# Layers 2 and 3 of a four-layer convolution stack: half-step inverse transform, and layer 3's strips multiplied in high and low parts

## The edit

- The inverse transform is done in the half-step form that layer 1's refinement already uses: 8 tiles of 8 channels in place of 16 of 4. The spectrum is loaded into S without the zero-filled diagonal O; columns are 16 products of 32 output rows for a tile (`inverse_pairs`), rows are six products with 64 rows of weights into a PSUM of two banks (`inverse_row_halves`). VectorE multiplies the result by `place` into D, and GpSimd adds D to X.
- Six of layer 3's strips of the sample before now stand between the inverse's tiles (strip n - 2 after the rows of tile n).
- A strip GW is rounded by ScalarE to GWH, GpSimd subtracts to give GWL (rings of two), and TensorE does nine products on rounded parts in place of three in full precision. The bands are split in the same way once.
- X is held in 10 slots of 16 channels in place of two whole samples; the order of the channel groups is (0, 2, 1, 3); group 3's result of sample b - 2 is added in step b.

```diff
-        O = sb("s_o", [P, P, C])
+        X = sb("s_x", [P, SLOTS, GC, W])
+        S = [sb(f"s_s{s}", [P, F, HALF_C]) for s in range(2)]
+        D = sb("s_d", [P, RING_D, 2 * CT * W])
+        GWH = sb("s_gwh", [P, RING_W, GC, QP], F32R)
+        GWL = sb("s_gwl", [P, RING_W, GC, QP], F32R)
+    RING_Z, RING_D, RING_W = 2, 2, 2
+    LAG = 2
+    FIRST = NI - LAG
...
 # ScalarE
+            def high_part(b, u):
+                g, w = strip_of(u)
+                act.wait_ge(gw_in[w], 16 * GROUPS * b + 16 * g + 16)
+                wait(act, conv3_done, UNITS * b + (u + 1 - RING_W))
+                act.activation(GWH[:, u % RING_W, :, :], GW[:, w, :, :], ACT.Copy).then_inc(gwh_done, 1)
...
+                for q in range(NI):
+                    if before and q >= LAG:
+                        high_part(b - 1, q - LAG)
                     if here:
+                        act.wait_ge(icols_done, NI * b + (q + 1))
+                        act.activation(ZH[:, q % RING_Z, :], pZ[q % 2][:, :], ACT.Copy).then_inc(zh_out, 1)
+                    if before:
+                        by_phase(b - 1, 1 - s, 1 + q // 4, range(2 * (q % 4), 2 * (q % 4) + 2))
...
 # GpSimd
+            def low_strip(b, u):
+                pool.wait_ge(gwh_done, UNITS * b + (u + 1))
+                _, w = strip_of(u)
+                pool.tensor_tensor(GWL[:, u % RING_W, :, :], GW[:, w, :, :], GWH[:, u % RING_W, :, :],
+                                   ALU.subtract).then_inc(gwl_done, 1)
+            def tile_sum(b, n):
+                if n % 4 == 0:
+                    pool.wait_ge(x_in[b % 3][n // 4], 64 * (b // 3) + 64)
+                pool.wait_ge(prod_done, NI * b + (n + 1))
+                x = pairs(b, n)
+                pool.tensor_tensor(x, x, D[:, n % RING_D, :].rearrange("p (h n) -> p h n", h=2), ALU.add)\
+                    .then_inc(x_sum[2], 1)
...
+                for n in range(NI):
+                    if before and n >= LAG:
+                        low_strip(b - 1, n - LAG)
+                    if here:
+                        tile_sum(b, n)
+                    if b > 1 and n == 2:
+                        result(b - 2, 3, ALL)
...
                 if before:
-                    result(b - 1, 1 - s, 0, ALL)
+                    for u in range(FIRST, MID):
+                        low_strip(b - 1, u)
+                        if u - FIRST < GC // CT:
+                            result(b - 1, 0, range(u - FIRST, u - FIRST + 1))
...
+                    for u in range(MID, UNITS):
+                        low_strip(b - 1, u)
+                        if u > MID:
+                            result(b - 1, 2, range(u - MID - 1, u - MID))
...
 # TensorE
             def convolve3(b, units):
                 for u in units:
-                    pe.wait_ge(gw_in[strip_of(u)[1]], 16 * GROUPS * b + 16 * (u // NW) + 16)
+                    pe.wait_ge(gwl_done, UNITS * b + (u + 1))
                     wait(pe, ow_done, UNITS * b + max(u - 2, 0))
                     for quad in range(3):
-                        ins = pe.matmul(pC[u % 3][:, :], B3[:, kind, quad, :],
-                                        GW[:, strip_of(u)[1], :, quad:quad + QUADS],
-                                        start=(quad == 0), stop=(quad == 2))
+                        for k, (w, g) in enumerate(((B3H, GWH), (B3H, GWL), (B3L, GWH))):
+                            ins = pe.matmul(pC[u % 3][:, :], w[:, kind, quad, :],
+                                            g[:, u % RING_W, :, quad:quad + QUADS],
+                                            start=(quad == 0 and k == 0), stop=(quad == 2 and k == 2))
...
+            def rows(b, n):
+                pe.wait_ge(zl_out, NI * b + (n + 1))
+                if n >= 1:
+                    pe.wait_ge(prod_done, NI * b + n)
+                elif b > 0:
+                    pe.wait_ge(x_sum[3], NT * b)
+                inverse_row_halves(pe, pR, ZH[:, n % RING_Z, :], ZL[:, n % RING_Z, :], inv_parts).then_inc(irows_done, 1)
             def body(b, s, here, before):
+                for n in range(NI):
+                    if here:
+                        rows(b, n)
+                    if before and n >= LAG:
+                        convolve3(b - 1, range(n - LAG, n - LAG + 1))
+                    if here and n + 2 < NI:
+                        columns(b, n + 2)
...
 # VectorE
+            def product(b, n):
+                dve.wait_ge(irows_done, NI * b + (n + 1))
+                if n >= RING_D:
+                    dve.wait_ge(x_sum[2], NI * b + (n + 1 - RING_D))
+                dve.tensor_tensor(D[:, n % RING_D, :].rearrange("p (c w) -> p c w", w=W),
+                                  pR[:, :].rearrange("p (c w) -> p c w", w=W),
+                                  place[:, :].unsqueeze(1).to_broadcast([P, 2 * CT, W]), ALU.mult).then_inc(prod_done, 1)
...
+                    low_columns(b, 0)
+                for n in range(NI):
+                    if here:
+                        if n + 1 < NI:
+                            low_columns(b, n + 1)
+                        product(b, n)
+                    if before and n >= LAG:
+                        taken(b - 1, range(n - LAG, n - LAG + 1))
+                    if here and n >= 2:
+                        pair_statistics(b, n - 2)
```

More of the change, by code:

```diff
@@ L1062, in _ @@
                     mix.spread(dve, HM, q + 2)
[L1065 to L1077, removed]
 def inverse_pairs(pe, psum, S, basis, t):
@@ L1423 @@
 GROUPS = C // GC
+ORDER = (0, 2, 1, 3)
+SLOTS = 10
 def strip_of(u):
@@ L1501, in layers2_and_3 @@
         small = sb("s_small", [P, 2])
-        inv_cols = sb("s_icols", [P, W])
+        inv_cols = sb("s_icols", [P, 4, W])
         inv_rows = sb("s_irows", [P, P])
+        place = sb("s_place", [P, W])
         inv_parts = sb("s_iparts", [P, 2, P], F32R)
@@ L1508, in layers2_and_3 @@
         pZ = [pb(f"s_pz{i}") for i in range(2)]
-        pA = [pb(f"s_pa{i}") for i in range(2)]
+        pR = ctx.enter_context(nc.psum_tensor("s_pa", [P, 2 * 512], F32))
+        pA = [pR[:, 512 * i:512 * i + 512] for i in range(2)]
         pC = [pb(f"s_pc{i}") for i in range(3)]
@@ L1521, in layers2_and_3 @@
         b_lo = sem("s_b_lo")
-        x_in = [[sem(f"s_x_in{s}{h}") for h in range(2)] for s in range(2)]
-        o_in = sem("s_o_in")
+        x_in = [[sem(f"s_x_in{s}{h}") for h in range(2)] for s in range(3)]
+        s_in = [sem(f"s_s_in{s}") for s in range(2)]
         icols_done = sem("s_icols_done")
@@ L1550, in layers2_and_3, with slot, channels, tile_of @@
         BANDS = 72 * 16
-        def tile_of(s, q):
-            return X[:, s, CT * q:CT * q + CT, :].rearrange("p c w -> p (c w)")
+        INV_BASES = half_step_bases(nc, "s", ("inv_cols", "inv_rows", "place_factor"))
+        def slot(b, g):
+            return (GROUPS * b + g) % SLOTS
+        def channels(b, g, c, n):
+            return X[:, slot(b, g), c:c + n, :]
+        def tile_of(b, q):
+            return channels(b, q // 4, CT * (q % 4), CT).rearrange("p c w -> p (c w)")
+        def pairs(b, n):
+            at = slot(b, 2 * (n // 4))
+            return X[:, at:at + 2, CT * (n % 4):CT * (n % 4) + CT, :].rearrange("p h c w -> p h (c w)")
         def last(b):
             return b == B - 1
+        def by_phase_out(bands):
+            return bands.rearrange("p a k m -> p (a k) m").rearrange("p k (f o) -> p k o f", f=PHASES)
+        def by_phase_in(bands):
+            return bands[:, :, :, :].rearrange("p a k m -> p (a k) m").rearrange("p k (o f) -> p k o f", f=PHASES)
         @block.sync
         def _(sp):
-            for dst, src in ((inv_cols[:, :], t.inv_cols), (inv_rows[:, :], t.inv_rows)):
+            for dst, src in zip((inv_cols[:, :, :], inv_rows[:, :], place[:, :]), INV_BASES):
                 sp.dma_start(dst, src).then_inc(bases_in, 16)
-            sp.wait_ge(cleared, 1)
-            sp.wait_ge(pool_cleared, 1)
-            load_diagonal(sp, O, t.o_sum, 0, o_in)
+            load_spectrum(sp, S[0], t.o_sum, 0, s_in[0])
             for dst, src in ((shifts[:, :, :], t.shifts), (alpha[:, :], t.alpha),
@@ L1568, in _, with load, replace, store @@
                 sp.dma_start(dst, src).then_inc(const_in, 16)
[L1570 to L1575, removed]
+            def load(b, g):
+                for c in range(0, GC, 8):
+                    k = GC * ORDER[g] + c
+                    sp.dma_start(channels(b, g, c, 8), x1[b, :, k:k + 8, :]).then_inc(x_in[b % 3][g // 2], 16)
+            def replace(b, g):
+                there = GROUPS * b + g + SLOTS
+                if there < GROUPS * B:
+                    sp.wait_ge(stored[b % 2][g], 32 * (b // 2) + 32)
+                    load(*divmod(there, GROUPS))
+            def store(b, g):
                 sp.wait_ge(out_done, GROUPS * b + (g + 1))
-                for c in range(GC * g, GC * g + GC, 8):
-                    sp.dma_start(out[b, :, c:c + 8, :], X[:, s, c:c + 8, :]).then_inc(stored[s][g], 16)
```

(145 more changed lines are left out.)

62 lines of the change are left out of this document (25 added, 37 removed).

## The program it belongs to

```python
def _gn(v, G=32, eps=1e-5):          # mean and variance over pairs of channels
    ...
    return ((g - m) / jnp.sqrt(s + eps)).reshape(v.shape)

# layer 1: spectral convolution of 32 x 32 modes; its last step is the inverse of the summed spectrum
x = x + idht_2d(out_ht)
# layer 2: one 3 x 3 stencil (from alpha, beta and 8 kernels) on every channel
k = jnp.einsum('a,ahw->hw', alpha[:8], kernels)
x = x + (_depthwise3x3(g, k) + g * beta[0] + _highpass(g) * alpha[8])      # g = _gn(x)
# layer 3: one 9 x 9 kernel on every channel
x = x + lax.conv_general_dilated(_gn(x), K, (1, 1), [(4, 4), (4, 4)])      # per channel
```

## Where the time went without the edit

| | |
|---|---|
| time, median of 3 runs | 3936.47 us |
| the profiled execution | 3935.12 us, span 3933.3 us |
| TensorE busy over the span | 3377.9 us (86%) |
| VectorE busy | 2878.7 us (73%) |
| ScalarE busy | 1458.2 us (37%) |
| GpSimd busy | 2213.5 us (56%) |
| TensorE busy, 3100 to 3300 us / 3300 to 3500 us | 194.08 / 190.71 us of 200 |
| GpSimd busy in the same two stretches | 82.20 / 53.30 us |
| VectorE busy in the same two stretches | 104.59 / 117.87 us |
| TensorE's granted clock in both | 1.00 |

### Profiler output for the unedited kernel

The page is one execution under the profiler, slowest core; times in us unless marked ns, Lnnn a source line. Parts: engine busy times, 40 slices in busy tenths (PEclk is TensorE's granted clock), DMA queues, the critical chain, the costliest instruction groups (busy, mean ns, idle before and its releaser), DMA issues. The chain is left out here.

```text
span 3933.3 us, 73256 instructions
## 1 busy us (share of the span) xinstructions
PE 3377.9 (86%) x22360; PEld 2627.5 (67%) x22360; DVE 2878.7 (73%) x4846; ACT 1458.2 (37%) x2413; POOL 2213.5 (56%) x1226
## 2 busy tenths in 40 slices
PE   0089999999999999999996666776679999999995
PEld 0068888888888888888875655555566676666752
DVE  4579999999999999999995645676565565556551
ACT  0044333333333333333331214665044444443541
POOL 0068888988988988989883002443023234322433
PEclk9999999999999999999998768998789999999997
DMA  9733333333333333333335595536725656574646
GB/s 218 149 75 91 98 89 94 98 91 92 98 91 92 98 90 94 97 92 91 98 80 181 198 198 163 148 104 137 138 70 128 157 133 163 136 174 125 160 106 165
DMA packets 599987, 481.94 MB, mean 123 GB/s; under 512 B 104640, under 2 KB 516096, under 8 KB 594944
## 3 DMA queue, kind: packets, MB, share of 16 engines
q1 hardware_dynamic: 596720, 476.51, 49.2%
q10 hardware_dynamic: 3088, 2.90, 0.3%
HBM read 262.21 MB, written 71.30 MB: 85 GB/s over the span
## 5 line engine op out<-in xcount | busy, mean ns | idle before, releaser
L415 POOL TENSOR_TENSOR c_pr<-c_pr 128x1024 f32<-128x1024 f32 x384 | 960.0, 2500 | 31.2 <-DVE c_pr L586 11.7
L586 DVE SCALAR_TENSOR_TENSOR c_pr<-c_p,b3p,c_x0o 128x512 f32<-128x512 f32 x640 | 475.2, 744 | 82.5 <-PE c_p L544 75.7
L1728 POOL TENSOR_TENSOR s_x<-s_x,s_ob 128x512 f32<-128x512 f32 x128 | 195.9, 1556 | 597.9 <-DMA s_ob<-s_ow 597.9
L595 DVE SCALAR_TENSOR_TENSOR c_py<-c_x0o,c_w,c_py 128x512 f32<-128x512 f32 x640 | 475.9, 744 | 23.9 <-ACT c_py L461 23.6
L544 PE MATMUL c_p<-c_yh,w_hi 128*128 128x512 f32 x1152 | 456.9, 397 | 7.6 <-DVE c_pr L586 6.5
L1780 PE MATMUL s_pc<-s_gw,s_b 128*128 128x512 f32 x960 | 423.9, 596 | 38.7 <-DMA s_gw<-s_g 20.8
L544 PE MATMUL c_p<-c_yl,w_hi 128*128 128x512 f32 x1152 | 455.5, 395 | 0.0
L544 PE MATMUL c_p<-c_yh,w_lo 128*128 128x512 f32 x1152 | 454.6, 395 | 0.0
L1312 POOL TENSOR_TENSOR r_out<-r_x,r_out 128x1024 f32<-128x1024 f32 x64 | 154.3, 2410 | 475.9 <-DVE r_out L1381 475.9
L441 POOL TENSOR_TENSOR c_xl<-c_x,c_xh 128x650 fp32r<-128x650 f32 x128 | 219.0, 1711 | 271.1 <-ACT c_xh L494 271.0
L1780 PEld LDWEIGHTS s_pc<-s_gw,s_b 128*128 128x128 f32 x960 | 179.9, 190 | 260.7 <-issue 237.8
(11 more groups left out here) (223 smaller groups left out, 7377.2 us busy)
## 6 DMA issues: line engine op xcount, KB each, us to landing
s_gw<-s_g SPq DMA_DIRECT2D x160, 272.0 KB, 6.1
c_x<-in_x_rows_dram SPq DMA_DIRECT2D x256, 160.0 KB, 3.3
c_x0o<-c_x0e SPq DMA_DIRECT2D x256, 130.0 KB, 2.4
st_x<-in_x_dram SPq DMA_DIRECT2D x64, 512.0 KB, 15.8
c_to<-c_te SPq DMA_DIRECT2D x256, 128.0 KB, 2.5
c_xr<-in_x_dram SPq DMA_DIRECT2D x256, 128.0 KB, 2.9
x<-c_out SPq DMA_DIRECT2D x256, 128.0 KB, 2.5
a_x<-x SPq DMA_DIRECT2D x64, 512.0 KB, 7.6
```

Of the source, the lines that this page charges most:

```text
L415: pool.tensor_tensor(PR[:, 2 * k:2 * k + 2, :], PR[:, 2 * k - 2:2 * k, :], PR[:, 2 * k:2 * k + 2, :], ALU.add).then_inc(add_done, 1)
L586: dve.scalar_tensor_tensor(rows(PR[:, k, :] if k < 8 else PL[:, m.s, :]), rows(p3[k % 3][:, :]), t.b3p[:, bass.ds(m.b, 1), k], shifted(m, ...
L595: dve.scalar_tensor_tensor(y, shifted(d, k), w1[:, k:k + 1], y, ALU.mult, ALU.add)\
L1728: ins = pool.tensor_tensor(x, x, OB[:, g % 2, :, c:c + CT, :].rearrange("p f c j -> p c j f"), ALU.add)
```

## Expected

TensorE was taken as the limit before, GpSimd's load after: 38 plus 37 us make about 75 in place of 90 a sample, 15 us for seven samples, 105, perhaps 10 more; 3820 us predicted, range 3755 to 3885.

## Timing with the edit

Run time went up by 2.2%.

The kernel after took 4023.82 us (median of 4 runs, 4020.04 to 4029.10) beside 3936.68 us for the kernel before: a ratio of 1.0224, 95% interval 1.0206 to 1.0241. It is 2.2% slower, 87 us.

What follows compares the result with a forecast made beforehand.

Steps and rivals of the forecast that it cites:

- the sign: Whole kernel: faster by over 0.2% was given 0.88, within 0.2% 0.04.
- the 2.7 forecast: Inverse, layers 2 and 3: an eight-channel tile costs TensorE 1.3 us columns plus 1.4 us rows, where two old took 4.7.
- A strip had been put at 2.1 us: Layer 3 on TensorE: a strip becomes nine products at 0.24 us, 2.1 us, from about 2.6 us.
- The step that failed: Layers 2 and 3: GpSimd's instruction times set a sample's time, making 90 us about 75.
- about 38 us for the inverse with six strips: Inverse stretch: GpSimd's 8 sums, 6 low parts and 4 results take 34 us, with the start some 38 us.
- the other 14 strips thus take about 37 us: Behind the inverse: strips cost GpSimd 3.0 us with a result between, about 2.4 us without; 14 take about 37 us.
- the 2.4 us for a strip's round through two buffers: Layer 3 behind the inverse: a strip without a result between goes round in about 2.4 us with two buffers.
- the 10 us: First sample's inverse and last sample's strips: may give 10 us more, beyond 105 us from seven samples.
- its rival: Strips' ScalarE-GpSimd-TensorE chain, rounding also holding the inverse: 4.5 us a strip, 160 strips, about 4000 us; no separate chance.
- The slower side: Whole kernel: slower by over 0.2%, given 0.08.

## Review

### Why the prediction was wrong

Main cause of the measured outcome: the strips in high and low parts cost 147 us. With the strips alone put back to full precision, and the new inverse kept, the kernel took 3876.44 us, ratio 0.9845 to the kernel before; with the parts it takes 4023.82 us. The prediction had put 3820 us and had the sign wrong. What makes the strips dear is the waits that came with them, and the lower clock that TensorE is granted in those: over six samples TensorE's idle time rose from 28 to 198 us.

TensorE's products came out cheaper than forecast in the inverse only. A tile of eight channels costs TensorE about 2.1 us (0.9 of rows, 1.15 of columns), less than the 2.7 forecast. A strip had been put at 2.1 us in place of 2.6. At full clock its nine products follow one another every 0.24 us and take 2.2 to 2.5 us; but over six samples, part of them at the lower clock, a strip kept TensorE busy for 2.9 us (346.54 us for 120 strips, 316.78 before). The saving of TensorE's time that the strips were changed for did not come.

The step that failed is the one from GpSimd's own load to the time of a sample: about 38 us for the inverse with six strips, and "the other 14 strips thus take about 37 us", 75 us together in place of 90. That added up GpSimd's instruction times, which were right (the 2.4 us for a strip's round through two buffers came from no row), and left out whom they stop and what stands ahead of them in other lists. In one steady sample (3503 to 3643 us of the trace) the inverse with its six strips took 50.2 us (3503.17 to 3553.36), the nine strips between it and the stencil 32.7 us (3553.36 to 3586.06), and the five behind the stencil 23.2 us (3620.00 to 3643.20), scale chain included: 106 us, where the forecast had 75. Nor did the 10 us come that the first sample's inverse and the last sample's strips were to give: the first sample's stencil began 12 us later, as the load of the bands had moved back in the queue. Three parts of the loss were measured. They are not the terms of a sum, as the kernel with full-precision strips still has the late first strip (TensorE waits 59.7 us for strips there); that kernel with the late strip mended was not run.

- VectorE's scale chain and GpSimd. The prediction took the chains as unchanged. In fact four steps of a chain, on 32 numbers a partition, rose from 0.18 to 0.19 us to 1.09 to 1.29 us, because they waited for GpSimd's running instruction: 4.06 us in each of 16 chains. With variance, correction and scale in PSUM the steps took 0.19 to 0.20 us and the kernel 3964.75 us, so this is worth 59 us. The Trainium skill, "SBUF — State Buffer", section "Who interferes with whom", says that a VectorE instruction with two inputs in SBUF contends with a GpSimd instruction that reads SBUF, that copies and tensor_scalar can contend too, and that the loser blocks until the other has ended; the trace agrees, with steps that end when GpSimd's 1.33 us or 1.53 us instruction does. Before the change the same steps show no such wait.
- The transfer of the first strip. The prediction named it only in its rival. The strip's DMA stands in the queue behind loads and stores of X; ScalarE's list has its rounding ahead of the inverse's, and TensorE waited 11.01 us for it in one steady sample. With the strips issued ahead of those loads and stores the kernel took 4002.75 us, 21 us less; the wait ahead of the inverse fell by 42 us, but 29 us came back as waits for low parts.
- The rest, 70 us (3946.89 with both repairs, the scales in PSUM and the first strips issued ahead, less 3876.44 with full-precision strips), goes with the way of a strip from ScalarE over GpSimd to TensorE: with both repairs TensorE still waits 172 us for low parts. With the low part taken for one of 16 channels the kernel took 3944.26 us, 80 us less, some 50 of which are the strip's way and GpSimd's lighter load by an estimate from the scale steps. Rounding two more strips ahead of each square root, on top of both repairs, gave 3962.30 us, 15 us more, as the low parts then met other scale steps. How the rest divides among ScalarE's order, the two buffers, GpSimd's load and the lower clock is open; more buffers were not tried.

The waits cost twice, because TensorE's clock falls in them: over six samples it was granted 1.00 before and 0.86 after, and the strips behind a 3.34 us wait ran with a product every 0.43 us in place of 0.24 until the clock rose again. These are the two levels of the clock, 1.2 and 2.4 GHz: the stretch of those strips has a granted clock of 0.50 (the figure behind GpSimd's 6.49 us), the four us ahead of the wait one of 1.00. What the lower clock alone cost was not separated by a run.

```profile
3628.73:3636.49 7.76, 6.74 (x17) 4.80 (x16) 5.58 (x7) 4.05 (x7) 6.49 (x5) 0.50 0.21 51
```

The rival that the prediction named, the chain through ScalarE and GpSimd with the inverse held too, at 4.5 us a strip and about 4000 us, comes nearest. Both its waits are there, and a strip took 3.6 us between the inverse and the stencil and 4.6 us behind it. But it did not name VectorE's scale steps, worth 59 us, so that its time lies close is in part luck. The slower side had been given 8 chances in 100; the sum behind the forecast took each engine by itself, and so each had room. GpSimd did have room (544 us busy of 854 in the six samples), but not at the moments at which the strips and the chains needed it.

### What to carry to other kernels

An idle engine is not a free one: before handing it work, look at what runs on the other engines at that very moment, and, if it shares a way to SBUF with VectorE, at the short dependent steps there. A product that reads its operand straight from a transfer has one wait; one that first needs two other engines inherits the whole of their lists, and a saving of a few tenths of a us a strip is soon smaller than one such wait. Where two changes come together, time the half that looks safe alone: here it was worth 63 us and the other cost 147.

### What was not expected of the hardware

- Small VectorE steps (128 x 32) took as long as the GpSimd instruction beside them, 1.09 to 1.29 us in place of 0.18 to 0.19 us; with at most one input in SBUF and the others in PSUM they took 0.19 to 0.20 us beside the same GpSimd work. The Trainium skill, "VectorE: DVE Perf Modes", section "Mode 2×_2P", says that PSUM has one read port for VectorE, so that modes using both SBUF ports are impossible with an operand there; that is in keeping with the copy of the scale, 1273 ns from SBUF and 191 ns from PSUM.
- The six row products of a tile, two halves of 64 rows of weights each, took 0.90 us from the first to the next operation (3503.17 to 3504.07), 0.15 us a product, where products with 128 rows of weights follow every 0.24 us.
